# Causal attention with two heads stacked in halves of TensorE's rows, and products alternating between the halves

### Which function is being tuned?

```python
Q = (X @ Wq.T + bq).reshape(B, S, H, d_head) * scale
K = (X @ Wk.T + bk).reshape(B, S, H, d_head) * scale
V = (X @ Wv.T + bv).reshape(B, S, H, d_head)
scores = jnp.einsum('bqhd,bkhd->bhqk', Q, K)
causal = jnp.tril(jnp.ones((S, S), bool))
scores = jnp.where(causal[None, None], scores, -jnp.inf)
attn = jax.nn.softmax(scores.astype(jnp.float32), axis=-1).astype(X.dtype)
out = jnp.einsum('bhqk,bkhd->bqhd', attn, V).reshape(B, S, D)
return out @ Wo.T + bo
```

### What was edited?

Four heads stand in two pairs of 64 partitions: heads 0 and 1 in partitions 0 to 63, heads 2 and 3 in 64 to 127. Each half has 48 rows of parts (high, low, high of the query against high, high, low of the key) and two rows for the maximum. Score products take 50 rows of one half and maxima products 48, and both alternate between the halves. Units hold at most two heads, both of one half, and are given to the steps in twos, 40 a round. In a step TensorE has two score products, then two units, and so on. The buffers are no longer zeroed, half as large, and loaded by 12 DMAs of 16 partitions instead of 4 (and one for the values, as before).

```diff
-STACK = P - 2
-APART = 4
+PAIRS = GH // 2
+HALF, STACK = P // 2, 3 * D
+FULL = STACK + 2
+HEAD_ORDER = [h for j in range(PAIRS) for h in (j, PAIRS + j)]
...
-        QS, KS = sb("QS", [P, SLOTS, GH, SEQ], F32R), sb("KS", [P, SLOTS, GH, SEQ], F32R)
+        QS, KS = sb("QS", [P, SLOTS, PAIRS, SEQ], F32R), sb("KS", [P, SLOTS, PAIRS, SEQ], F32R)
...
-        units = [(qt, k0, w, h0, min(CHUNK // w, GH)) for qt in range(POS_TILES)
+        units = [(qt, k0, w, side * PAIRS + j, min(CHUNK // w, PAIRS)) for qt in range(POS_TILES)
                  for k0, w in [(k, min(CHUNK, (qt + 1) * P - k)) for k in range(0, (qt + 1) * P, CHUNK)]
-                 for h0 in range(0, GH, min(CHUNK // w, GH))]
+                 for j in range(0, PAIRS, min(CHUNK // w, PAIRS)) for side in range(2)]
...
-        WHOLE, FIRST = 7, NU * 7 // 16
-        ahead = [list(range(FIRST + (NU - FIRST) * s // WHOLE, FIRST + (NU - FIRST) * (s + 1) // WHOLE)) if s < WHOLE else
-                 list(range(FIRST * (s - WHOLE) // (NS - WHOLE), FIRST * (s - WHOLE + 1) // (NS - WHOLE))) for s in range(NS)]
+        WHOLE, FIRST = 7, NU * 7 // 32 * 2
+
+        def twos(first, last, s, n):
+            some = (last - first) // 2
+            return list(range(first + some * s // n * 2, first + some * (s + 1) // n * 2))
+        ahead = [twos(FIRST, NU, s, WHOLE) if s < WHOLE else twos(0, FIRST, s - WHOLE, NS - WHOLE) for s in range(NS)]
...
-            pool.memset(QS[:, 0, :, :].bitcast(F32), 0.0).then_inc(zeros_done, 1)
...
-                for half in range(2):
-                    sp.dma_start(QS[half:P:APART, slot, :, :].rearrange("p h n -> p (h n)").bitcast(F32),
-                                 rows[0, :, half:half + 1, :].broadcast_to([D, 2, GH * SEQ])).then_inc(stack_in[slot], 16)
-                    sp.dma_start(KS[half:P:APART, slot, :, :].rearrange("p h n -> p (h n)").bitcast(F32), rows[1])\
-                        .then_inc(stack_in[slot], 16)
+                for side in range(2):
+                    q, k = (qk_dram[:, x, n, :, :].rearrange("c (r h) n -> c r h n", h=GH)[:, :, side * PAIRS:(side + 1) * PAIRS, :]
+                            .rearrange("c r h n -> c r (h n)") for x in range(2))
+                    for stack, parts in ((QS, (q[0], q[1], q[0])), (KS, (k[0], k[0], k[1]))):
+                        for i, part in enumerate(parts):
+                            first = side * HALF + i * D
+                            sp.dma_start(stack[first:first + D, slot, :, :].rearrange("p h n -> p (h n)").bitcast(F32), part)\
+                                .then_inc(stack_in[slot], 16)
...
-            for slot in range(1, SLOTS):
-                for stack in (QS, KS):
-                    pool.memset(stack[:, slot, :, :].bitcast(F32), 0.0).then_inc(zeros_done, 1)
...
-            dve.memset(KS[:, 0, :, :].bitcast(F32), 0.0).then_inc(k_blank, 1)
...
-                        act.activation(PT[:, s % PTS, h, off:CHUNK], psS[(GH * s + h) % BANKS][:, off:CHUNK], ACT.Exp)\
+                        act.activation(PT[:, s % PTS, HEAD_ORDER[h], off:CHUNK], psS[(GH * s + h) % BANKS][:, off:CHUNK], ACT.Exp)\
...
+                side, j = divmod(h0, PAIRS)
+                rows = slice(side * HALF, side * HALF + STACK)
                 for h in range(nh):
-                    ins = pe.matmul(bank[:, h * w:(h + 1) * w], QS[0:STACK, slot, h0 + h, qt * P:(qt + 1) * P],
-                                    KS[0:STACK, slot, h0 + h, k0:k0 + w], start=True, stop=True, skip_group_check=True)
+                    ins = pe.matmul(bank[:, h * w:(h + 1) * w], QS[rows, slot, j + h, qt * P:(qt + 1) * P],
+                                    KS[rows, slot, j + h, k0:k0 + w], start=True, stop=True, skip_group_check=True)
...
-            def scores(n, s, h):
+            def scores(n, s, i):
...
+                side, j = divmod(HEAD_ORDER[i], PAIRS)
+                rows = slice(side * HALF, side * HALF + FULL)
...
-                pe.matmul(psS[tile % BANKS][:, off:CHUNK], KS[:, slot, h, kt * P:(kt + 1) * P],
-                          QS[:, slot, h, c * CHUNK + off:(c + 1) * CHUNK], start=True, stop=True).then_inc(s_done, 1)
+                pe.matmul(psS[tile % BANKS][:, off:CHUNK], KS[rows, slot, j, kt * P:(kt + 1) * P],
+                          QS[rows, slot, j, c * CHUNK + off:(c + 1) * CHUNK], start=True, stop=True).then_inc(s_done, 1)
...
-                for h in range(GH):
-                    scores(n, s, h)
-                    if h < len(todo):
-                        unit(*todo[h])
+                for i in range(0, GH, 2):
+                    scores(n, s, i)
+                    scores(n, s, i + 1)
+                    for k in todo[i:i + 2]:
+                        unit(*k)
```

### Where does the old version spend its time?

The page is one execution under the profiler, slowest core; times in us unless marked ns, Lnnn a source line. Parts: engine busy times, 40 slices in busy tenths (PEclk is TensorE's granted clock), DMA queues, the critical chain, the costliest instruction groups (busy, mean ns, idle before and its releaser), DMA issues. The chain is left out here.

```text
span 1936.0 us, 35139 instructions
## 1 busy us (share of the span) xinstructions
PE 1665.4 (86%) x9922; PEld 1300.6 (67%) x9922; DVE 1377.0 (71%) x3710; ACT 1033.3 (53%) x2472; POOL 679.8 (35%) x843
## 2 busy tenths in 40 slices
PE   6999897679964681999999999986899999888896
PEld 5987786569963461555455555544799999777675
DVE  6589999256657873999888888823666666566666
ACT  3455465146645760366667667674556666533332
POOL 2445598410017623021136767610000000165551
PEclk8688899789986995799999999998999999999998
DMA  9323356554435884233254645415854444544541
GB/s 345 103 51 81 93 135 177 166 160 132 133 113 157 288 313 114 51 82 89 58 124 127 176 139 167 126 50 152 263 172 132 134 132 134 159 119 138 148 142 60
DMA packets 291881, 272.75 MB, mean 141 GB/s; under 512 B 138153, under 2 KB 260714, under 8 KB 289644
## 3 DMA queue, kind: packets, MB, share of 16 engines
q1 hardware_dynamic: 267960, 215.41, 38.3%
q0 software_dynamic: 18432, 50.36, 8.4%
q10 hardware_dynamic: 5332, 4.96, 0.8%
HBM read 136.84 MB, written 133.69 MB: 140 GB/s over the span
## 5 line engine op out<-in xcount | busy, mean ns | idle before, releaser
L1836 ACT ACTIVATE ca_PT<-ca_psS 128x512 f32<-128x512 f32 (+3 forms) x768 | 336.1, 495 | 222.2 <-PE ca_psS L1873 194.7
L1856 PE MATMUL ca_psM<-ca_KS,ca_QS 126*128 126x512 f32 (+3 forms) x768 | 258.1, 390 | 49.6 <-DMA ca_KS<-ca_one_rows 42.6
L1401 POOL DMA_INDIRECT g_y<-ys_scratch,pos x128 | 125.4, 980 | 460.4 <-POOLq L68 364.0
L1873 PE MATMUL ca_psS<-ca_QS,ca_KS 128*128 128x512 f32 (+3 forms) x768 | 279.2, 371 | 4.1 <-ACT ca_PT L1836 3.9
L1751 DVE CUSTOM_DVE_ANT_0 ca_masked_row<-ca_psM,mask_row 128x384 f32<-128x384 f32 (+3 forms) x512 | 224.2, 486 | 63.3 <-PE ca_psM L1856 49.4
L1873 PEld LDWEIGHTS ca_psS<-ca_QS,ca_KS 128*128 128x128 f32 x768 | 144.1, 190 | 143.0 <-ACT ca_PT L1836 95.0
L1856 PEld LDWEIGHTS ca_psM<-ca_KS,ca_QS 126*128 126x128 f32 x768 | 145.0, 201 | 98.5 <-DMA ca_KS<-ca_one_rows 43.0
L1755 DVE TENSOR_REDUCE ca_part<-ca_psM 128x1 f32<-128x512 f32 x256 | 163.3, 684 | 16.5 <-PE ca_psM L1856 14.5
L1885 PE MATMUL ca_psO<-ca_PT,ca_VA 128*17 128x512 f32 (+3 forms) x1536 | 161.0, 491 | 6.1 <-ACT ca_OT L1828 5.9
L981 PE MATMUL f_psU<-ffn_hi,f_x_hi 128*128 x428 | 157.4, 368 | 5.7 <-DVE f_x_lo L1071 5.6
L782 PE MATMUL fa_psO<-fa_weighed,ident 128*128 128x256 f32 x512 | 134.1, 421 | 24.3 <-DVE fa_weighed L576 24.3
(11 more groups left out here) (255 smaller groups left out, 4400.3 us busy)
## 6 DMA issues: line engine op xcount, KB each, us to landing
xs_scratch<-fa_blank SPq DMA_DIRECT2D x32, 640.0 KB
x_sb<-xs_scratch SPq DMA_DIRECT2D x143, 128.0 KB
ys_scratch<-x_sb SPq DMA_DIRECT2D x143, 128.0 KB, 1.7
ca_QS<-qk_scratch SPq DMA_DIRECT2D x32, 512.0 KB
ca_KS<-qk_scratch SPq DMA_DIRECT2D x32, 512.0 KB
xs_scratch<-fa_blank SPq DMA_DIRECT2D x32, 384.0 KB, 6.6
x_sb<-in_ffn SPq DMA_DIRECT2D x16, 608.0 KB, 4.0
room<-xs_scratch SPq DMA_DIRECT2D x71, 128.0 KB, 2.2
```

The source lines that it names most:

```text
L1401: pool.indirect_dma_start(y[:, t % R, k, :], None, y_dram, bass.IndirectOffsetOnAxis(pos[:, t, k:k + 1], 0)).then_inc(got[t % R], 16)
L1836: act.activation(PT[:, s % PTS, h, off:CHUNK], psS[(GH * s + h) % BANKS][:, off:CHUNK], ACT.Exp)\
L1856: ins = pe.matmul(bank[:, h * w:(h + 1) * w], QS[0:STACK, slot, h0 + h, qt * P:(qt + 1) * P], KS[0:STACK, slot, h0 + h, k0:k0 + w], start= ...
L1873: pe.matmul(psS[tile % BANKS][:, off:CHUNK], KS[:, slot, h, kt * P:(kt + 1) * P], QS[:, slot, h, c * CHUNK + off:(c + 1) * CHUNK], start=T ...
```

### How fast was the old version?

| what | before |
|---|---|
| median of 3 runs (lowest to highest) | 1944.38 us (1936.48 to 1947.08) |
| the profiled execution: its own time / its span | 1937.76 us / 1936.0 us |
| PE, PEld, DVE, ACT, POOL busy over the span | 86%, 67%, 71%, 53%, 35% |
| first maxima product to the last | 765.2 to 1269.6 us |
| first score product to the last | 799.8 to 1311.2 us |
| score products: count, busy | 768, 279.2 us |
| maxima products: count, busy | 768, 258.1 us |
| exponentials (ACT): count, busy, idle before | 768, 336.1 us, 222.2 us |

### Faster or slower?

Slower: a run takes 7.9% more time than it did.

| what | before | after |
|---|---|---|
| median (lowest to highest), 10 runs each | 1944.76 us (1936.48 to 1948.75) | 2101.54 us (2085.53 to 2136.01) |
| ratio to the kernel before (95% interval) | | 1.0795 (1.0754 to 1.0837) |
| the profiled execution: its own time / its span | 1937.76 / 1936.0 us | 2096.6 / 2094.4 us |
| first score product to the last | 799.8 to 1311.2 us | 802.0 to 1467.2 us |

The kernel became 8% slower, 157 us by the medians. Two of the ten runs of the kernel after, at 2123 and 2136 us, count as slow and are left out of the ratio. The first score product starts 2 us later and the last one 156 us later: the loss lies in the attention steps.

A forecast was written before the change was run, and what follows sets the result against it. TensorE was taken to bound the attention steps at 2.66 us each, with VectorE the bound after the change. 1944 us less 35 for overlap and 15 at the start gave 1894 us, range 1860 to 1932.

The forecast's parts named there:

- The term for the overlap (35 us off): Attention steps: products in different row halves run side by side, freeing 0.6 us a step, 7 to 8% of 470 us.
- the bound that VectorE's work sets: Attention steps: with TensorE at about 2.1 us a step, VectorE bounds, hardly below its own 83 us per 100.
- a loss of evenness in VectorE's work: Attention steps: units in twos, two or four to a step, cost VectorE some evenness; no separate size, within the 35 us.
- The start (15 us off): Ahead of attention: TensorE's 43.0 us wait shrinks by 15 us without zeroing and with QS and KS loads 2.0 to 1.5 MB.
- The way to slower that the prediction named: Attention: 0.50 clock for a fifth of the stage and no halves overlap, about 2010 us; slower by over 0.5%: chance 0.07.

### Why was the prediction wrong?

The prediction was 1894 us, with 1860 to 1932 as its range; the kernel took 2101.54 us, 1.0795 times the kernel before.

**The term for the overlap (35 us off) failed at the full clock too.** The prediction priced the overlap at 0.6 us a step, up to the bound that VectorE's work sets. The halves do overlap: two score products of 512 columns take 0.49 us where two that share rows take 0.72. The Trainium skill, in "TensorEngine Tiling (Array Packing)" under "Key Properties", says that tiles work in parallel; the trace agrees, with that number. But where both ran at the full clock, a step went only from 2.75 us (the new order with 128 rows) to 2.70 (overlapping halves of 64 rows): TensorE's busy time in 200 us fell from 198 to 184, and the difference became waits, 9.3 us of them for exponentials. The same page, under "PSUM Bottleneck", says that tiling speeds up TensorE but not the emptying of its banks; the trace agrees, with the fourth score product of a step, which left TensorE idle for 0.28 us until the first exponential had freed a bank. Halving the exponentials took TensorE's wait for them from 9.3 to 1.5 us and won back only 11 us, hardly more than the spread of the runs, so that wait is not all of it. Nor do the maxima banks account for the rest by the trace: TensorE sat idle for them for 0.9 us. What else holds the step stays open.

**The cost of the new order was undersized.** The prediction named a loss of evenness in VectorE's work, and took it into its 35 us without a figure. The changed order of units and heads alone, on the rows of before, took 1967 us, 25 us slower than the kernel before in the same comparison (1942 us), at a clock of 1.00. The trace fits the reason given: in 200 us the weight loads of maxima products waited 13.2 us for banks that VectorE frees, 2.1 before; no run tried it apart. The other 135 us lie between that order and the changed kernel, and hold the clock's loss less the little that the overlap gained. From the trace, 450 us at 4.00 us are 112 steps that each lost 4.00 - 2.71 = 1.29 us: 145 us for the clock, an estimate.

**The start (15 us off) failed.** The prediction expected TensorE's wait of 43.0 us ahead of the stage to shrink with the zeroing gone and less to load; it was 43.7. The zeroing was worth a few us: from the last store of queries and keys to the first load passed 9.2 us in place of 13.7, and with zeroing put back into the changed kernel (with 64 rows) the wait was 47.2 us. The loads lost as much: from the first load to the first maxima product passed 30.5 us in place of 25.7, though they carry fewer bytes: with 12 DMAs of 16 partitions in place of 4, the DMA engines moved 137 GB/s in place of 187.

**The way to slower that the prediction named was the one that came**, in its first half: the clock at 0.50 with fewer rows. It was given for a fifth of the stage, and anything slower a chance of 7%; it was two thirds of the stage. Its second half, no overlap of the halves, did not come. The evidence at hand was that the first maxima products ran at 0.50 while TensorE was busy for 33 of 35 us, which says that busy time does not settle the clock; the prediction quoted it for this way alone and left it out of its sum. Those products had 126 rows, so they did not point at the rows, and many rows alone do not grant the full clock.

### What carries over to other kernels?

Before products of a tuned kernel are narrowed to fewer rows, ask what holds its clock: rows of zeros that look wasted can help to keep TensorE at 2.4 GHz, here at a difference of 4.00 against 2.71 us a step. Judge a packing of the array by the granted clock and by the unchanged products beside it (1.05 against 1.91 us), not by busy time. And two products at a time need not shorten a step, here 2.75 to 2.70 us at the full clock: look at which bank the next product waits for before counting a gain.

### What was not expected of the hardware?

- TensorE busy for 822 of 825 us of the stage, and granted a mean clock of 0.54, with 48 and 50 rows in its maxima and score products.
- Rows that hold zeros count: 14 more of them in each product (and in the maxima products two that hold the maximum), with the buffers zeroed once ahead of the stage, moved the mean clock of the stage from 0.66 to 0.89.
- Two products in different halves of the rows raised the clock over the same products in one half (0.66 against 0.54), although they finish sooner.
